# Two heads per matmul pair in the 16-head attentions, and a feed-forward unrolled into one program

### Which function is being tuned?

```python
# causal attention (L1), 16 heads of 8 features
scores = einsum('bhqd,bhkd->bhqk', q, k) * scale - slopes * dist
attn = softmax(where(causal, scores, -inf)); out = einsum('bhqk,bhkd->bhqd', attn, v) @ Wo.T
# windowed attention (L3): key blocks of 128 before, at and behind the query's
scores = where(abs(k_pos - q_pos) <= 128, scores, -inf); softmax, values, Wo as above
# feed-forward (L1): 128 -> 512 -> 512 -> 512 -> 128
h = silu(x @ w1 * s1) * (x @ w2 * s2)
h = gelu(h @ h1 * sh1); h = gelu(h @ h2 * sh2); y = h @ w3 * s3
```

### What was edited?

The feed-forward's loop becomes one straight program for four blocks; the gates of block b come before the last matmuls of block b-1. In the attention a head's rows shrink from 72 to 105 to at most 57, so that one head sits in partitions 0 to 63 and another in 64 to 127; the first-pass score and the second-pass score of a turn use different halves, and their masks follow behind both. In the windowed attention the second pass has no masks: POOL zeroes the masked exponentials before the values are taken. The position slopes come by a DMA of a broadcast row and no longer by a POOL copy, and the memset of the query tile falls away in the causal attention.

```diff
 def l1_ffn(k):
-        with nc.Fori(0, NTOK - BLK + 1, BLK) as tb:
-            with stage(nc, "g_ready", ...
+                for b in range(NBLK):
+                    gates(b)
+                    if b:
+                        third(b - 1)
+                    ups(b)
+                    first(b)
+                    second(b)
+                third(NBLK - 1)
...
 def head_attention(k, pre, causal):
-    RAW, FULL = (102, 105) if causal else (72, 75)
+    masks_second = cuts if causal else [[] for _ in second]
+    LANES, SPLIT = 2, ((0, 0), (0, 1), (0, 2), (1, 0), (1, 1), (2, 0))
+    SLOPES = 6 if causal else 0
+    RAW = 8 * len(SPLIT) + SLOPES
+    FULL = RAW + 3
+    lane_rows = lambda lane, n: slice(64 * lane, 64 * lane + n)
+    head_first = lambda t: 2 * (t % 2) + t // 2
+    head_second = lambda t: 2 * (1 - t % 2) + t // 2
...
-                    own(pool.memset(QX[64:96, :, :, :], 0.0))
                 else:
-                    own(pool.memset(KX[64:96, :, :, :], 1.0))
+                    own(pool.memset(KX[32:64, :, :, :], 1.0))
+                    own(pool.memset(KX[96:P, :, :, :], 1.0))
...
-                    mm = nc.tensor.matmul(PS[:, n % 3, 0:e - c], QX[0:RAW, u % 3, g, blk(i, P)], KX[0:RAW, u % 3, g, c:e], start=True, stop=True)
+                    rows = lane_rows(lane, RAW)
+                    mm = nc.tensor.matmul(PS[:, n % 3, 0:e - c], QX[rows, u % 3, g, blk(i, P)], KX[rows, u % 3, g, c:e], start=True, stop=True)
...
                 def values(u, x):
                     h, j, c, e = second[x]
                     pe.wait_ge(exp_done, N2 * u + HG * x + HG)
+                    if cuts[x] and not causal:
+                        pe.wait_ge(cut_done, cut_count(u, x + 1))
...
                                 score(p, x, t)
                             if 1 <= p <= UNITS and x < G2:
                                 score_turned(p - 1, x, t)
+                            if p < UNITS and x < G1:
+                                score_masks(p, x, t)
+                            if 1 <= p <= UNITS and x < G2:
+                                turned_masks(p - 1, x, t)
...
+                def cut(u, x):
+                    h, j, c, e = second[x]
+                    pool.wait_ge(exp_done, N2 * u + HG * x + HG)
+                    for i in cuts[x]:
+                        sign = 1 if i <= j else -1
+                        v = PT[:, (G2 * u + x) % SLOTS, :, i * P - c:(i + 1) * P - c]
+                        pool.affine_select(out=v, in_=v, compare_op=ALU.is_ge, fill=0.0, base=0, pattern=[[0, HG], [sign, P]], channel_multiplier=-sign).then_inc(cut_done, 1)
```

### Where does the old version spend its time?

How to read it: one execution, slowest core, us unless ns; L and a number is a source line. 1 busy time by engine, 2 the same in 40 slices (tenths; PEclk the granted TensorE clock), 3 DMA queues, 4 the chain that set the end, 5 groups by cost and what they waited for, 6 DMA issues and landing times. The chain is left out here.

```text
span 3636.2 us, 55305 instructions
## 1 busy us (share of the span) xinstructions
PE 2885.8 (79%) x21554; PEld 1508.8 (41%) x21554; DVE 1842.6 (51%) x3514; ACT 1413.7 (39%) x2696; POOL 769.9 (21%) x631
## 2 busy tenths in 40 slices
PE   6566777778877499989868888898888778778986
PEld 3454247423367234434422222342333543555545
DVE  5311254388963388710378888202674333636633
ACT  4211433433233246642356777322221322234552
POOL 1000006145526211000444340002530001230003
PEclk9676878878878789989879999998999889888987
DMA  2022001121101322100041020000520001023302
GB/s 107 15 69 66 0 17 43 34 76 64 46 25 43 103 52 36 22 1 0 13 69 26 10 28 1 0 0 17 132 59 0 1 1 47 18 64 67 49 9 70
DMA packets 86474, 136.33 MB, mean 37 GB/s; under 512 B 13319, under 2 KB 52199, under 8 KB 84947
## 3 DMA queue, kind: packets, MB, share of 16 engines
q1 hardware_dynamic: 79187, 118.50, 13.1%
q0 software_dynamic: 7040, 14.43, 1.4%
HBM read 106.81 MB, written 25.85 MB: 36 GB/s over the span
## 5 line engine op out<-in xcount | busy, mean ns | idle before, releaser
L1608 ACT ACTIVATE at_pt<-PS 128x384 f32<-128x384 f32 (+3 forms) x704 | 288.7, 455 | 237.5 <-PE PS L1520 202.3
L1658 DVE TENSOR_REDUCE at_mp<-PS 128x1 f32<-128x384 f32 (+3 forms) x640 | 313.6, 538 | 114.7 <-PE PS L1508 98.5
L1505 PE MATMUL PS<-at_kx,at_qx 72*128 72x384 bf16 (+5 forms) x640 | 219.0, 347 | 66.5 <-DMA at_kx<-L_attn_a_parts 27.0
L1518 PE MATMUL PS<-at_qx,at_kx 105*128 105x512 bf16 (+5 forms) x704 | 214.4, 314 | 8.1 <-ACT at_pt L1608 6.3
L4017 ACT ACTIVATE ls_pt<-PS,ls_far 128x512 f32<-128x512 f32 x256 | 155.7, 685 | 25.6 <-PE PS L3838 23.1
L4164 DVE CUSTOM_DVE_ANT_0 PS<-PS,ls_pt 128x1024 f32<-128x1024 f32 x128 | 154.1, 1239 | 19.2 <-ACT ls_pt L4017 16.2
L2289 DVE TENSOR_TENSOR_SCAN mb_ring<-PS,mb_ring 128x1024 f32<-128x1024 f32 x64 | 146.6, 2291 | 18.9 <-POOL mb_ring L2228 6.7
L2244 PE MATMUL PS<-mb_ring,ident 128*128 128x512 f32 x256 | 147.2, 727 | 6.1 <-DVE mb_ring L2294 6.0
L989 ACT ACTIVATE mx_h<-PS,small_L 128x128 f32<-128x128 f32 x312 | 89.1, 370 | 145.1 <-PE PS L873 72.9
L2273 ACT ACTIVATE PS<-mb_dt,mb_a 128x1024 f32<-128x1024 f32 x64 | 71.6, 1118 | 174.8 <-DVE mb_ring L2289 169.5
L873 PE MATMUL PS<-mx_g,mx_w 128*128 128x128 f32 x624 | 99.4, 310 | 45.5 <-DVE mx_w L1066 16.0
(11 more groups left out here) (805 smaller groups left out, 6514.6 us busy)
## 6 DMA issues: line engine op xcount, KB each, us to landing
rw_arena<-rw_v_rows SPq DMA_DIRECT2D x32, 512.0 KB, 4.6
dl_arena<-in_fir_bank SPq DMA_DIRECT2D x32, 256.0 KB, 3.1
lnA<-mb_rows SPq DMA_DIRECT2D x16, 512.0 KB, 3.6
XN<-mb_rows SPq DMA_DIRECT2D x16, 512.0 KB, 3.6
ffn_place<-in_ffn_L SPq DMA_DIRECT2D x4, 1152.0 KB, 17.4
at_qx<-L_attn_a_parts SPq DMA_DIRECT2D x24, 192.0 KB
at_kx<-L_attn_a_parts SPq DMA_DIRECT2D x72, 64.0 KB
at_qx<-L_attn_b_parts SPq DMA_DIRECT2D x24, 192.0 KB
```

The lines of the kernel that those rows point to most:

```text
L1505: mm = nc.tensor.matmul(PS[:, n % 3, 0:e - c], QX[0:RAW, u % 3, g, blk(i, P)], KX[0:RAW, u % 3, g, c:e], start=True, stop=True)
L1518: mm = nc.tensor.matmul(PS[:, 3 + n % 3, 0:e - c], KX[0:FULL, u % 3, g, blk(j, P)], QX[0:FULL, u % 3, g, c:e], start=True, stop=True)
L1608: nc.scalar.activation(PT[:, y % SLOTS, g, 0:e - c], PS[:, 3 + n % 3, 0:e - c], ACT.Exp, scale=SCALE).then_inc(exp_done, 1)
L1658: nc.vector.tensor_reduce(best, sc, AX.X, ALU.max).then_inc(s_maxed, 1)
```

### What were the times without the change?

| what | value |
|---|---|
| median of the runs | 3632.12 us |
| the profiled execution, its span | 3637.97 us, 3636.2 us |
| TensorE (PE) busy | 2885.8 us, 79% |
| VectorE (DVE), ScalarE (ACT), GpSimd (POOL) busy | 1842.6, 1413.7, 769.9 us |
| causal attention, main stage | about 1274 to 1590 us of the span |
| first call of the feed-forward starts its matmuls | at 1598.98 us |
| windowed attention, main stage | about 3285 to 3515 us |
| first and second scores (L1505, L1518), busy | 219.0 and 214.4 us |
| mask matmuls (L1508, L1520), busy | 131.4 and 133.8 us |
| row maxima on VectorE (L1658), busy | 313.6 us |
| exponentials on ScalarE (L1608), busy | 288.7 us |

### What did the forecast say?

TensorE was taken to bound the feed-forward, with some 2,900 us unchanged. From 3632 us, 28 (feed-forward), 10 (windowed attention) and 5 (causal attention) came off, giving about 3588 us, range 3530 to 3640.

### What happened to the run time?

New time over old: 1.0072, so slower.

The changed kernel takes 3661.31 us (median of 17 runs, 3633.43 to 3675.53) against 3632.27 us of the kernel before (17 runs): 1.0072 times as long, 95% interval 1.0051 to 1.0092. The profiled execution took 3669.53 us, its span is 3667.8 us.

A forecast was written before the change was run, and what follows sets the result against it.

The forecast's parts named there:

- The feed-forward: Feed-forward, TensorE-bound: placing the next block's gates behind the old block's last hidden layer saves 14 us a call, 28 us for two.
- the joins: Feed-forward, between blocks of 512 tokens: three of four close, 3 x 4.6 = 14 us a call.
- The price of a change of shape: Attention on TensorE: about 0.09 us each; two in each of 32 turns cost up to 5.8 us a windowed unit.
- the first step that failed: Causal attention, all masks kept: pairing (6 us a unit) and changes of array shape (7 us) about cancel.
- The sum: Whole kernel: 3632 - 28 (feed-forward) - 10 (windowed attention) - 5 (causal attention) = about 3588 us.
- The pairs: Two scores of a turn side by side in row halves: save about 3.7 us a windowed unit, 6 us a causal one.
- POOL's cut: Windowed attention, second pass: dropping 14 x 4 masks saves about 3.2 us a unit; POOL's 15 us a unit is mostly hidden.
- The causal attention's start: Causal attention: losing a POOL memset that holds back the layer norm's end saves about 5 us.
- The named way to a slower kernel: Attentions: shape changes cost twice the estimate, values wait for POOL's cuts, 6 us in 14 units; about 3670 us; slower 0.11.

### Why was the prediction wrong?

The forecast was 3588 us, 44 us less than before; the change made the kernel 29 us longer. By sublayer, in us, forecast and measured: feed-forward -28 and -22, windowed attention -10 and +41, causal attention -5 and +9, the rest 0 and +4.

The main cause of the measured time is the change of the array's shape around every mask: in the changed kernel a score uses 64 rows of the array and the mask behind it all 128. With the masks cut into 64-row matmuls that stay in their score's half, and the rest as it was, the kernel went from 1.0072 to 0.9914 of the kernel before; the causal attention from 378.5 to 345.9 us and the windowed one from 322.8 to 291.6, 64 us together. A change costs about 0.10 us: a 384-column score is followed by a 128-row mask after 0.27 us instead of 0.17. The Trainium skill says in "TensorEngine Tiling (Array Packing)", Key Properties, that changing the tiling mode drains TensorE; the trace agrees in that the change costs time, these 0.10 us. Some of the 64 us came by the clock, since the granted clock of the windowed attention's main stage rose with that edit from 0.74 to 0.83; how much was not separated.

**The feed-forward, forecast 28 us, measured 22.** The mechanism was right: a block takes 37.76 us without a gap (38.2 forecast). The size was off because the loss was read from one block, 42.83 us, whose first matmuls ran at the lower clock; the starts of the second hidden layer were 41.8, 40.0 and 41.7 us apart in that call, so the joins gave 10.1 and 12.1 us a call.

**The price of a change of shape, forecast 0.09 us, measured 0.10.** The number was right by luck: it was read from the start of the f32 values behind a bf16 zeroing matmul, both of 128 rows, which is not a change between 64 and 128 rows.

**The passes without a partner: the first step that failed.** The prediction counted two changes of shape in each turn of a unit that runs two passes, set them against the time that the pairs save, and found the two to about cancel. An attention has eight units of four heads; TensorE runs the first pass of one beside the second pass of the unit before, and a unit's time here runs from the last output to its own, so the six middle ones hold a pair of passes each. But the first pass of the first unit and the second pass of the last unit run alone. No score has a partner there to save time, and masks still cost two changes. The first pass alone grew from 24.0 to 28.6 us in the causal attention and from 17.9 to 22.8 in the windowed one, and the causal attention's last unit from 27.5 to 31.6. The sum had nothing for these 14 us (4.6, 4.9 and 4.1). With masks in halves the two first passes took 24.3 and 17.8 us, at the same clock of 0.50 as with the changes of shape; the causal attention's last unit took 30.1, so of its 4.1 us only 1.5 are shown to be the changes.

**The pairs: cancelled by luck.** In the causal attention the six middle units took 215.6 us before and 214.4 after, as forecast. But the change also took a copy of the slopes off POOL, and the sum put that at nothing. Before, in five of the six units, a VectorE instruction for the maxima took 2.80 us while POOL made this copy, and TensorE waited 2.2 to 2.8 us behind it (start us, us; in the bracket the wait before):

```profile
1401.50 3.60 POOL L1623 CAST at_qx<-at_slt 6x4096 bf16<-6x4096 f32 x1 [31.15 <-ACT at_pt L1608]
1402.33 2.80 DVE L1665 TENSOR_TENSOR at_nm<-at_mp 128x16 f32<-128x16 f32 x1
1405.38 0.23 PE L1505 MATMUL PS<-at_kx,at_qx 102*128 102x128 bf16 x1 [2.20 <-DVE at_mp L1658]
```

After, the same instruction takes 0.19 us, and these waits are gone. The sixth unit has no copy in either kernel and shows the pairs with their changes of shape without it, before and after, both at the full clock (the stretch, its us, busy us of PE, PEld, DVE, ACT and POOL with counts, the granted clock, DMA share and GB/s):

```profile
1513.92:1546.45 32.53, 31.97 (x269) 14.55 (x268) 27.10 (x63) 21.90 (x51) 0.00 (x0) 1.00 0.01 3
1529.82:1564.35 34.53, 33.29 (x269) 11.18 (x267) 27.67 (x63) 22.63 (x51) 0.00 (x0) 1.00 0.01 3
```

It lost 2.0 us, while the other five gained 3.2 us together. No run removes the copy alone. In the windowed attention 1 to 2 us less were forecast for such a unit; at the full clock the sixth of them took 26.55 us instead of 25.78, and 28.72 with row halves but without POOL's cut.

**The clock: a term that the sum did not have.** Everything was priced at the clock of the kernel before. After the change the windowed attention's first unit ran at a granted clock of 0.50 throughout, and its part with pairs took 39.0 us instead of 29.1 (0.86 before); in the causal attention that part took 37.3 us at 0.87 instead of 32.6 at 0.96. Of the windowed attention's six middle units, at 1.00 before, three ran at 0.77 to 0.78 and one at 0.93; the six grew by 19.6 us in all. Its last unit has no masks on TensorE after the change, and still grew from 20.0 us at 1.00 to 26.1 at 0.57. These stretches hold about 40 us of the loss, in part changes of shape, in part the clock. With POOL's cut alone, or with row halves alone, the clock in the middle units is 1.00; with halves alone they are still 2.7 to 3.0 us longer each. What made the clock fall is not shown.

**POOL's cut, forecast to save most of 3.2 us a unit.** With the cut alone the windowed unit fell from 25.78 to 25.48 us and the last grew by 2.4; the kernel took 0.9993 of the time before (0.997 to 1.0017). TensorE's busy time did fall, by 2.8 us a unit, but the time did not follow: TensorE's waits for the maxima, the exponentials and the cuts rose from 0.7 to 2.9 us a unit. Taking work off the busiest engine was booked as time. On top of row halves, where TensorE has no slack (28.26 of 28.72 us busy), the cut does bring 2.2 us in a unit at the full clock (28.72 without, 26.55 with).

**The causal attention's start, forecast 5 us, measured 2.** Without the memset the first score came 55.6 us behind the start of the layer norm instead of 57.5.

**The named way to a slower kernel** gave 3670 us, near the measured 3661, but for other reasons: it had the changes of shape at twice the estimate, and they cost 0.10 us; it had waits for the cuts, and the trace has TensorE wait 0.4 us in all for POOL's cuts.

**What stays open.** With masks in halves the windowed attention is still 10 us longer than before, 7 of them in its last unit, which runs at a clock of 0.53. That unit without masks on TensorE ran at 0.50 to 0.57 in four traces in halves, and at 0.77 and 1.00 in two in full rows. What makes that difference was not tried, nor were row halves with neither masks nor POOL's cut, which would tell what of the lower clock belongs to the halves.

### What carries over to other kernels?

Try matmuls in row halves as a stream of one shape: put the small accumulating matmuls between them (here masks) into the same halves, even if there are twice as many. Here that turned a loss into a gain in the causal attention (378.5 to 345.9 us, against 369.5 before), but not in the windowed one (291.6 us, against 281.7 before), so measure each. Price a pipelined order stage by stage, and look at the first and the last unit, where the partner that pays for an overhead is missing. List everything that a diff removes, also on engines that are off the critical path: a copy on POOL held up VectorE, and through it TensorE. Work taken off the busiest engine is time only as far as the loop's other waits allow; a unit with the other engines' busy times and the waits beside it tells how far that is.

### What did the runs show of the hardware?

- Two scores in opposite row halves start within 0.01 us of each other and overlap fully; a turn of two 384-column scores and two masks fell from 0.45 us in full rows to 0.28.
- A change between 64-row and 128-row matmuls costs about 0.10 us at the full clock and about the same at half: at 1.2 GHz a 384-column score was followed by its mask after 0.32 us in the kernel before (1407.04 to 1407.36 in its trace), and after 0.43 us in the changed one (3277.30 to 3277.73).
- In the first windowed unit in row halves with changes of shape, TensorE was recorded busy for 61.09 of 61.74 us, and the granted clock stayed at 1.2 GHz to the end. In full rows without masks it also did, with 46.21 of 49.28 us recorded busy.
- A VectorE instruction of 128x16 with two inputs took 2.80 us while POOL ran a 3.60 us copy of 6x4096 from f32 to bf16, and 0.18 us in the unit without the copy.
- Zeroing a diagonal in four blocks of 128x128 f32 in place took POOL 0.637 us, where another affine select over the same 512 columns took 1.092.
